# A graph-attention and routed-experts kernel: new step orders for every engine, the sum of x and the graph output on VectorE, and the first expert number of each eight loaded one step group earlier

### What is the reference?

```python
x = x + graph_attention(layernorm(x), adj)      # W, att_src, att_dst; 4 heads, masked by adj
z = layernorm(x)
h = rmsnorm(z, ln1_w)                           # q: 4 heads, k and v: 2, rotary, causal softmax
z = z + attention(h) @ wo.T
flat = rmsnorm(z, ln2_w).reshape(-1, 128)
probs = softmax(flat @ router_w.T)              # 8 experts
tp, ti = top_k(probs, 2); tp = tp / (sum(tp) + 1e-9)
weights = sum(tp[..., None] * one_hot(ti, 8), axis=1)
for e in range(8):                              # hidden width 341
    hh = silu(flat @ w1[e].T) * (flat @ w3[e].T)
    out = out + weights[:, e:e+1] * (hh @ w2[e].T)
return x + z + out
```

### What does the change do?

All lists of steps are written anew (those of the middle bodies are shown in part; FILLING and DRAINING are replaced in the same way). The step G.ot leaves GpSimd, and VectorE does the sum right behind its own part of G.ot. The expert number of tile 0 is read behind the up projections of tile 7 of the window before (F.u.7), with the waits that belong to it; only in body 4 it is still read ahead of E.u.0.

```diff
-ORDER = {
-    "pe": """
-        T.yT G.h F.x.7 T.wo F.u.7 F.t.6 G.st T.f G.p1.0 F.d.6 A.hN E.x.0 T.lg G.p1.1 T.lt E.u.0 A.q E.x.1 F.t.7 T.rank G.o1.0 E.u.1 F.d.7 G.v1.0
-        E.t.0 E.x.2 G.p1.2 G.o1.1 E.d.0 E.u.2 G.v1.1 E.t.1 A.k E.x.3 E.d.1 G.p1.3 E.u.3 E.t.2 G.o1.2 A.s2.0 E.x.4 E.d.2 G.v1.2 E.u.4 E.t.3 A.o2.0
-        E.x.5 G.o1.3 A.v2.0 E.u.5 A.s2.1 G.v1.3 E.d.3 A.o2.1 E.t.4 E.x.6 G.ot A.v2.1 E.d.4 A.o2.2 E.u.6 A.v2.2 E.t.5 A.o2.3 E.d.5 A.v2.3""".split(),
...
-    "dve": """
-        T.id T.yT N.nx T.wo G.sp F.u.7 A.z F.g.7 G.c.0 F.d.6 G.p1.0 G.c.1 T.lg E.u.0 G.p1.1 E.g.0 T.le T.rank T.lw E.u.1 F.d.7 E.g.1 A.q E.d.0 G.c.2
-        E.u.2 G.p1.2 E.g.2 E.d.1 G.c.3 A.kk G.p1.3 E.u.3 A.s2.0 E.g.3 A.s2.1 E.d.2 E.u.4 E.g.4 T.tab A.s2.2 E.d.3 E.u.5 E.g.5 A.s2.3 G.ot E.d.4 A.rb
-        E.u.6 E.g.6 M.na E.d.5""".split(),
-    "pool": """
-        T.ms F.s.6 T.sc.0 F.s.7 T.sc.1 T.sc.2 E.s.0 T.sc.3 E.s.1 E.s.2 T.sc.4 N.nx T.sc.5 G.ot T.sc.6 E.s.3 T.sc.7 M.na E.s.4 E.s.5""".split(),
...
-}
+ORDER = {
+    "pe": """
+        T.yT F.x.7 G.h F.t.6 F.u.7 T.wo G.st F.d.6 G.p1.0 T.f E.x.0 F.t.7 G.p1.1 T.lg A.hN T.lt F.d.7 E.u.0 G.o1.0 G.p1.2 E.x.1 T.rank G.v1.0 E.u.1
+        A.q E.t.0 G.o1.1 G.p1.3 E.x.2 E.d.0 E.u.2 G.v1.1 E.t.1 A.k E.x.3 E.d.1 E.u.3 E.t.2 G.o1.2 A.s2.0 E.x.4 G.v1.2 E.d.2 G.o1.3 E.u.4 A.o2.0
+        E.t.3 E.x.5 G.v1.3 A.v2.0 E.u.5 A.s2.1 A.o2.1 E.d.3 E.x.6 A.v2.1 G.ot E.t.4 A.o2.2 E.d.4 E.u.6 A.v2.2 E.t.5 A.o2.3 E.d.5 A.v2.3""".split(),
...
+    "dve": """
+        T.id N.nx A.z T.yT G.sp F.u.7 T.wo F.g.7 F.d.6 G.c.0 G.p1.0 G.c.1 T.lg F.d.7 T.le E.u.0 G.p1.1 E.g.0 T.lw E.u.1 T.rank G.c.2 E.g.1 A.q E.d.0
+        E.u.2 G.p1.2 E.g.2 G.c.3 E.d.1 A.kk G.p1.3 E.u.3 A.s2.0 E.g.3 A.s2.1 E.d.2 E.u.4 E.g.4 T.tab A.s2.2 E.u.5 A.s2.3 E.d.3 E.g.5 G.ot E.d.4 M.na
+        E.u.6 A.rb E.g.6 E.d.5""".split(),
+    "pool": """
+        T.ms F.s.6 T.sc.0 T.sc.1 F.s.7 T.sc.2 E.s.0 N.nx E.s.1 T.sc.3 T.sc.4 E.s.2 T.sc.5 T.sc.6 E.s.3 M.na T.sc.7 E.s.4 E.s.5""".split(),
...
+}
...
@@ -598,14 +598,6 @@
                         pool.wait_ge(S["e8in"], 2 * t)
                     pool.tensor_tensor(r3[:], ve_t[:], half[:, 0, :], ALU.pow).then_inc(S["r3"], 1)
 
-                def ot():
-                    pool.wait_ge(S["og"], g + 1)
-                    if late(g, 2):
-                        pool.wait_ge(S["z"], 4 * (g - 1))
-                        pool.wait_ge(S["hT_ps"], g - 1)
-                        pool.wait_ge(S[f"bst{p}"], 8 * (g - p))
-                    pool.tensor_tensor(x1[p][:], xs[p][:], og[:], ALU.add).then_inc(S["x1"], 1)
-
                 def sc(i):
                     if i == 0:
                         pool.wait_ge(S["slots"], RANK * t + RANK)
@@ -634,7 +626,7 @@
                     pool.indirect_dma_start(out_rows, bass.IndirectOffsetOnAxis(xt[r][:, C:C + 1].bitcast(I32), 0),
                                             ys[r][:], None, compute_op=ALU.add, **bound).then_inc(S["zs"], 16)
 
-                return {"nx": nx, "na": na, "ms": ms_, "ot": ot, "sc": sc, "s": scatter}
+                return {"nx": nx, "na": na, "ms": ms_, "sc": sc, "s": scatter}
 
             steps(-1, 1)["nx"]()
             phase1(pool, steps, "pool")
@@ -955,6 +947,11 @@
                                       g2[:].rearrange("p (n d) -> p n d", d=HD),
                                       ri1[:].rearrange("p b h -> p (b h)").unsqueeze(2).broadcast_to([L, GB * NH, HD]),
                                       ALU.mult).then_inc(S["og"], 1)
+                    dve.wait_ge(S["og"], g + 1)
+                    if late(g, 2):
+                        dve.wait_ge(S["hT_ps"], g - 1)
+                        dve.wait_ge(S[f"bst{p}"], 8 * (g - p))
+                    dve.tensor_tensor(x1[p][:], xs[p][:], og[:], ALU.add).then_inc(S["x1"], 1)
                     if isinstance(g, int) and g == 0:
                         dve.wait_ge(S["prep_ps"], 3)
                         dve.tensor_tensor(projw[:], projw[:], a0[:, 0:QKV], ALU.subtract).then_inc(S["prep"], 1)
@@ -1327,8 +1324,20 @@
                     return up_w, down_w
 
                 def expert(r):
-                    held[(g, r)] = weights_of(nc.values_load(
-                        expert_at(g - 4, p, r), engines=[mybir.EngineType.PE], min_val=0, max_val=NE - 1,
+                    load_expert(g, p, r)
+
+                def first_expert(n, q):
+
+                    if is_last(n - 4):
+                        pe.wait_ge(S["last"], 1)
+                    else:
+                        pe.wait_ge(S["table"], n - 3)
+                    pe.sem_inc(S["turn_pe"], 1)
+                    load_expert(n, q, 0)
+
+                def load_expert(n, q, r):
+                    held[(n, r)] = weights_of(nc.values_load(
+                        expert_at(n - 4, q, r), engines=[mybir.EngineType.PE], min_val=0, max_val=NE - 1,
                         skip_runtime_bounds_check_because="the table takes the lesser of a count and NE - 1"))
 
                 def turn_x(r):
@@ -1341,13 +1350,8 @@
 
                 def up(r):
                     q = r % 2
-                    if r == 0:
-                        if is_last(g - 4):
-                            pe.wait_ge(S["last"], 1)
-                        else:
-                            pe.wait_ge(S["table"], g - 3)
-                        pe.sem_inc(S["turn_pe"], 1)
-                        expert(0)
+                    if r == 0 and g == 4:
+                        first_expert(g, p)
                     (w1_e, w3_e), _ = held[(g, r)]
                     pe.wait_ge(S["xT"], k8 + r + 1)
                     pe.matmul(h1_p[:, 0:HID], xT[q][:], w1_e, start=True, stop=True).then_inc(S["h1"], 1)
@@ -1356,6 +1360,8 @@
                     pe.matmul(h3_p[:, 0:HID], xT[q][:], w3_e, start=True, stop=True).then_inc(S["h3"], 1)
                     if r < RING - 1:
                         expert(r + 1)
+                    elif g - 4 < NW - 1:
+                        first_expert(g + 1, 1 - p)
 
                 def turn_h(r):
                     pe.wait_ge(S["hu"], k8 + r + 1)

```

More of the change, by code:

```diff
@@ L49 @@
         "pe": """
-            W.w.1.0 G.h W.w.12.1 G.st W.w.2.2 G.p1.0 W.w.1.3 G.p1.1 W.w.5.4 G.p1.2 W.w.1.5 G.o1.0 G.v1.0 G.p1.3 W.w.2.6 G.o1.1 W.w.3.7 G.v1.1 W.w.2.8
-            G.o1.2 W.w.6.9 G.v1.2 G.o1.3 W.w.2.10 G.v1.3 W.w.2.11 G.ot""".split(),
+            W.w.1.0 G.h W.w.11.1 G.st W.w.1.2 G.p1.0 W.w.3.3 G.p1.1 W.w.5.4 G.p1.2 W.w.1.5 G.o1.0 W.w.1.6 G.v1.0 W.w.1.7 G.p1.3 W.w.1.8 G.o1.1 W.w.3.9
+            G.v1.1 W.w.2.10 G.o1.2 W.w.3.11 G.v1.2 W.w.4.12 G.o1.3 W.w.2.13 G.v1.3 W.w.1.14 G.ot""".split(),
         "act": """
-            G.h G.st G.p1.0 G.o1.0 G.p1.1 G.v1.0 G.p1.2 G.o1.1 G.v1.1 G.p1.3 G.o1.2 G.v1.2 G.o1.3 G.v1.3""".split(),
+            G.h G.st G.p1.0 G.o1.0 G.p1.1 G.v1.0 G.o1.1 G.p1.2 G.v1.1 G.o1.2 G.p1.3 G.v1.2 G.o1.3 G.v1.3""".split(),
         "dve": """
-            G.sp G.c.0 G.p1.0 G.c.1 G.p1.1 G.c.2 G.p1.2 G.c.3 G.p1.3 N.nx G.ot M.na""".split(),
+            G.sp G.c.0 G.p1.0 G.c.1 G.p1.1 N.nx G.c.2 G.p1.2 G.c.3 G.p1.3 G.ot M.na""".split(),
         "pool": """
-            N.nx G.ot M.na""".split(),
+            N.nx M.na""".split(),
         "sp": """
@@ L80 @@
+            G.o1.1 W.w.2.5 A.s2.0 G.v1.1 W.w.2.6 G.o1.2 W.w.2.7 A.o2.0 W.w.2.8 A.s2.1 A.v2.0 W.w.1.9 A.o2.1 G.v1.2 W.w.3.10 A.v2.1 G.o1.3 A.o2.2
+            W.w.4.11 A.v2.2 G.v1.3 A.o2.3 G.ot A.v2.3""".split(),
         "act": """
-            A.hN G.h A.v T.f G.st T.lt A.kk G.p1.0 T.wo G.o1.0 A.s2.0 A.s2.1 G.p1.1 G.v1.0 A.o2.0 T.lg G.o1.1 A.v2.0 G.p1.2 G.v1.1 A.o2.1 A.s2.2
-            A.v2.1 G.o1.2 G.p1.3 G.v1.2 A.o2.2 A.s2.3 G.o1.3 A.v2.2 G.v1.3 A.o2.3 T.rank A.v2.3""".split(),
+            G.h A.hN G.st T.rank A.v G.p1.0 T.f T.wo T.lt G.o1.0 G.p1.1 A.kk G.v1.0 G.p1.2 G.o1.1 T.lg G.v1.1 A.s2.0 A.s2.1 A.o2.0 G.o1.2 G.p1.3
@@ L83 @@
+            A.v2.0 A.s2.2 G.v1.2 A.o2.1 A.v2.1 A.s2.3 A.o2.2 G.o1.3 A.v2.2 G.v1.3 A.o2.3 A.v2.3""".split(),
         "dve": """
-            T.yT G.sp T.wo A.q G.c.0 T.lg G.p1.0 A.kk T.rank T.id G.c.1 A.s2.0 A.s2.1 T.le G.p1.1 G.c.2 G.p1.2 A.s2.2 A.s2.3 T.lw N.nx G.c.3 G.p1.3
-            G.ot A.z A.rb M.na""".split(),
+            G.sp T.yT N.nx G.c.0 G.p1.0 G.c.1 G.p1.1 G.c.2 T.wo A.q T.lg G.p1.2 T.id A.kk T.rank G.c.3 T.le A.s2.0 A.s2.1 T.lw G.p1.3 A.z A.s2.2
+            A.s2.3 A.rb G.ot M.na""".split(),
@@ L86 @@
         "pool": """
-            T.ms T.sc.0 T.sc.1 T.sc.2 N.nx T.sc.3 T.sc.4 T.sc.5 G.ot T.sc.6 T.sc.7 M.na""".split(),
+            T.ms T.sc.0 T.sc.1 T.sc.2 N.nx T.sc.3 T.sc.4 T.sc.5 T.sc.6 T.sc.7 M.na""".split(),
+        "sp": """
+            N.nx T.fx T.f""".split(),
+    },
+    {
+        "pe": """
+            T.yT G.h A.hN W.w.2.0 T.wo G.st G.p1.0 T.f A.q T.lg G.p1.1 T.lt W.w.4.1 G.o1.0 A.k G.v1.0 W.w.6.2 G.p1.2 T.rank W.w.2.3 G.p1.3 G.o1.1
+            A.s2.0 G.v1.1 W.w.1.4 G.o1.2 W.w.8.5 A.o2.0 G.v1.2 A.s2.1 A.v2.0 G.o1.3 A.o2.1 W.w.1.6 G.v1.3 A.v2.1 W.w.3.7 A.o2.2 G.ot W.w.3.8 A.v2.2
```

(100 more changed lines are left out.)

125 lines of the change are left out of this document (28 added, 97 removed).

### What did one profiled run look like?

The page is one execution under the profiler, slowest core; times in us unless marked ns, Lnnn a source line. Parts: engine busy times, 40 slices in busy tenths (PEclk is TensorE's granted clock), DMA queues, the critical chain, the costliest instruction groups (busy, mean ns, idle before and its releaser), DMA issues. The chain is left out here.

```text
span 1526.3 us, 39081 instructions
## 1 busy us (share of the span) xinstructions
PE 1393.4 (91%) x10866; PEld 983.8 (64%) x10866; DVE 1184.6 (78%) x3971; ACT 1078.7 (71%) x4062; POOL 906.9 (59%) x816
## 2 busy tenths in 40 slices
PE   6888899999999999999999999999999999889785
PEld 3445666776667676766666767676666667665453
DVE  4677788888888888888888888888888887775442
ACT  4686777777787787777777778777777778754231
POOL 2144566666666666666666666666666666556433
PEclk9999999999999999999999999999999999999998
DMA  7112132333333333333333333333333332223322
GB/s 194 28 47 59 34 76 53 71 69 71 66 61 64 71 64 64 56 71 69 71 66 61 65 69 59 65 61 71 69 69 67 60 67 46 52 52 62 42 31 22
DMA packets 175633, 95.98 MB, mean 63 GB/s; under 512 B 33174, under 2 KB 171070, under 8 KB 175166
## 3 DMA queue, kind: packets, MB, share of 16 engines
q0 software_dynamic: 46208, 34.51, 16.7%
q1 hardware_dynamic: 128253, 58.79, 15.1%
q10 hardware_dynamic: 960, 0.20, 0.1%
HBM read 41.65 MB, written 43.40 MB: 56 GB/s over the span
## 5 line engine op out<-in xcount | busy, mean ns | idle before, releaser
L634 POOL DMA_INDIRECT out<-ys,xt x264 | 424.7, 1609 | 284.1 <-DMA out<-ys,xt 215.2
L618 POOL DMA_INDIRECT routed<-fx,slot x256 | 271.1, 1059 | 159.7 <-DVE fx L1035 85.9
L1372 PE MATMUL bank<-w_s,hsT 128*128 (+1 forms) x1584 | 236.7, 285 | 20.4 <-ACT hsT L793 20.0
L1372 PEld LDWEIGHTS bank<-w_s,hsT 128*128 128x128 f32 (+1 forms) x1584 | 201.0, 192 | 60.6 <-ACT hsT L793 48.0
L1353 PE MATMUL bank<-w_s,xT 128*128 x528 | 207.4, 474 | 15.3 <-issue 12.1
L730 ACT ACTIVATE p<-ub,nm 128x128 f32<-128x128 f32 x512 | 199.2, 402 | 5.3 <-DVE nm L938 3.8
L1116 DVE SCALAR_TENSOR_TENSOR hg<-sg,bank 128x341 f32<-128x341 f32 x264 | 133.3, 505 | 83.3 <-ACT sg L781 83.2
L1356 PE MATMUL bank<-w_s,xT 128*128 x528 | 195.7, 452 | 1.1 <-DVE hu L1124 1.1
L781 ACT ACTIVATE sg<-bank,xt 128x341 f32<-128x341 f32 x264 | 146.7, 556 | 66.0 <-PE bank L1353 59.3
L793 ACT ACTIVATE hsT<-bank 128x384 f32<-128x384 f32 x264 | 131.6, 498 | 74.7 <-PE bank L1365 74.5
L741 ACT ACTIVATE p<-bank,nm 128x128 f32<-128x128 f32 x512 | 180.9, 373 | 4.3 <-DVE nm L944 2.9
(11 more groups left out here) (177 smaller groups left out, 2920.1 us busy)
## 6 DMA issues: line engine op xcount, KB each, us to landing
xt<-routed SPq DMA_DIRECT2D x264, 65.5 KB, 1.9
xT_in<-in_xt SPq DMA_DIRECT2D x32, 256.0 KB, 2.9
xs<-in_x SPq DMA_DIRECT2D x32, 256.0 KB
fx<-fx SPq DMA_DIRECT2D x32, 256.0 KB, 2.7
out<-x SPq DMA_DIRECT2D x32, 256.0 KB
out<-ys,xt POOLq DMA_INDIRECT x264
routed<-fx,slot POOLq DMA_INDIRECT x256
w_s<-in_w SPq DMA_DIRECT2D x2, 1364.0 KB
```

The source lines that it names most:

```text
L618: pool.indirect_dma_start(routed, bass.IndirectOffsetOnAxis(slot[p][:, i:i + 1], 0), fx[p][:, i // GB, i % GB, :], None).then_inc(S[f"sc{p ...
L634: pool.indirect_dma_start(out_rows, bass.IndirectOffsetOnAxis(xt[r][:, C:C + 1].bitcast(I32), 0), ys[r][:], None, compute_op=ALU.add, **bo ...
L1372: last = pe.matmul(y_p[:, 0:C], hsT[r % 2][0:n, c, :], w2_e[c], start=c == 0, stop=c == 2)
```

### What were the times without the change?

| | before |
|---|---|
| median of 3 runs | 1526.49 us (1522.62 to 1528.51) |
| profiled execution | 1528.38 us, span 1526.3 us |
| TensorE (PE) matmul busy | 1393.4 us, 91% |
| VectorE (DVE) busy | 1184.6 us, 78% |
| ScalarE (ACT) busy | 1078.7 us, 71% |
| GpSimd (POOL) busy | 906.9 us, 59% |
| mean granted TensorE clock | 0.995 of full speed |

### Did it help?

The edit saved 2.8% of the run time.

| | before | after |
|---|---|---|
| median, measured side by side | 1527.5 us (1522.62 to 1531.3) | 1483.3 us (1479.76 to 1488.28) |
| ratio | 1 | 0.9715, 95% interval 0.9684 to 0.9747 |
| span of the profiled execution | 1526.3 us | 1486.3 us |
| mean granted TensorE clock | 0.995 | 0.989 |

A forecast was written before the change was run, and what follows sets the result against it. The prediction took TensorE to bound the kernel. From 1526.5 us it took 12 us for the read and 3 us for the orders, with nothing for the sum: 1511.5 us, range 1496 to 1525 us.

The forecast's parts named there:

- TensorE bounds the middle, and only its idle time can be won: Middle bodies: TensorE is busy 383.7 of 400 us, so only its idle time, some 4%, can move the time.
- The read of the first expert number behind the up projections of tile 7 gives 12 us: Ahead of the up projection TensorE waits for issue 30 times, 12.1 us in all; moving the read gives minus 12 us.
- The new orders change the other waits by 3 us net: TensorE's waits for turned hidden values, routed tiles and weighing, 42.4 us together: some shrink, others appear, net 3 us less.
- The sum on VectorE is off the path: Sum of x and graph output: 22 us more VectorE work, nothing on the path; GpSimd's scatters get 40 us of room.
- The way to the slower side: VectorE delivers gated values and rankings late, TensorE waits 1.0 us more in 32 bodies: net 20 us more; slower: 0.09.

### Why was the prediction right on the read and wrong on the size?

The main cause of the 44 us is the new order of the middle bodies, and the forecast had given the orders 3 us. With the read moved, the sum on VectorE and the old lists the kernel took 1511.2 us; with nothing added but the new lists of the middle bodies it took 1482.3 us, as fast as the whole change at 1483.3 us. A middle body went from 42.14 to 40.90 us, and of these 1.24 us some 1.0 us are waits of TensorE: for the turned hidden values (0.68 us per body), for the weighing behind it (0.18 us), and now and then for a routed tile.

**TensorE bounds the middle, and only its idle time can be won.** Right. Its busy time hardly changed, 1393.4 to 1390.4 us, and its idle time fell from 133 to 96 us.

**The read of the first expert number behind the up projections of tile 7 gives 12 us.** Right for the read alone: moved alone it gave a ratio of 0.9929 to the kernel before (0.9902 to 0.9956), about 11 us, and the wait for issue of 12.1 us left the trace. Under the new lists it is not shown to give as much. Put back in the changed kernel, the ratio rose from 0.9715 to 0.9760, some 7 us with overlapping intervals, and the wait for issue was 1.8 us in all: there the lists cover most of the read by themselves.

**The new orders change the other waits by 3 us net.** This is the step that failed, with 29 us measured (1511.2 to 1482.3 us) where 3 us stood. The forecast had the right list of waits, 42.4 us in all, and then took a small number because the new waits can't be read from the lists. The trace of the kernel before was more telling than that. Its waits between 600 and 1000 us, some nine bodies:

```profile
PE bank L1372 <- ACT hsT L793: 6.1, 9, 0.7
...
PE bank L1365 <- DVE ys L1137: 1.6, 9, 0.2
```

Two of the waits came in every body, 9 times in 400 us, with nearly the same length, so they belonged to the order and not to chance, and an order made anew for all engines could take them out. Worked out by these waits, 0.86 us in each of some 25 middle bodies, 21 us were at stake and not 3, and the time would have been 1493 us; the range ended at 1496, and even this estimate is 10 us above the measured time. What can't be had from the row is whether the wait goes or only moves. With a single step of ScalarE moved in the old list, the wait for the hidden values went and waits for the turned probabilities and the weighing came, in all slightly more (13.3 us in 400 against 12.1). With the lists of TensorE, ScalarE and VectorE new and those of GpSimd and SyncE old, the kernel took 1599.6 us.

**The sum on VectorE is off the path.** This step, priced at nothing, failed too. Under the old lists the kernel with the sum on VectorE took 1511.2 us and without it 1518.4 us; the intervals of the ratios overlap (0.9879 and 0.9929), but all four runs lie below all ten, so some 7 us are likely. Under the new lists the sum is on the path. With it back on GpSimd behind a scatter the changed kernel took 1551.5 us, and ahead of that scatter 1501.8 us, against 1483.3 us on VectorE. The new list of VectorE needs the sum soon, for the norm, and the next load of x waits for it. The forecast took it that TensorE hardly waits for VectorE, where the trace of the kernel before had four rows of such waits, of 5.8 to 11.1 us each over the whole span. It priced the sum's 0.69 us of VectorE time and GpSimd's room, and not the hand-over between two queues, which was the larger thing. So the three parts of the change can't simply be added: the read gave 11 us alone and some 7 us in the changed kernel, the sum's engine some 7 us under the old lists and, by the place of the sum on GpSimd, 16 or 68 us under the new ones.

**The way to the slower side**, a VectorE that is loaded more and delivers late, did not come: it was busy 355.5 of 400 us and TensorE's waits for it were 0.7 us in that stretch.

What stays open is which steps of the new middle lists do it. The lists of TensorE, ScalarE and VectorE don't do it without new ones for GpSimd and SyncE; whether both of those are needed, or one, wasn't run.

### What carries over to other kernels?

A wait of the bounding engine that returns at the same place and with the same length in every turn of a loop is made by the order, and a change of the order can win it; count such rows apart from the scattered ones when you price one. Count on it only when all queues are ordered together: a queue that is served in order passes the wait to whatever stands behind, and two queues off the critical path that kept their old order, GpSimd's and SyncE's, turned a gain of 3% over the kernel before into a loss of 4%. And when a small operation moves to another engine, look at what stands behind its result in the consumer's queue, since the hand-over can cost more than the operation.
